# Moving the third value projection behind the first key maximum, with products of zeros around the turned keys

**Trace summary.** The page is one execution under the profiler, slowest core; times in us unless marked ns, Lnnn a source line. Parts: engine busy times, 40 slices in busy tenths (PEclk is TensorE's granted clock), DMA queues, the critical chain, the costliest instruction groups (busy, mean ns, idle before and its releaser), DMA issues.

```text
span 268.5 us, 4528 instructions; the slowest of 8 cores (266.4 to 268.5 us)
## 1 busy us (share of the span) xinstructions
PE 256.1 (95%) x1509; PEld 206.1 (77%) x1509; DVE 218.9 (82%) x621; ACT 158.3 (59%) x391; POOL 164.7 (61%) x118
## 2 busy tenths in 40 slices
PE   8979798989999999999999999999999999999983
PEld 7767575656676778878888888888888888888972
DVE  4987999999777565768888987987988888889476
ACT  2484798878788856637536634643763562655502
POOL 3485400082700592798597597597787959539982
PEclk9997999999999999999999999999999999999999
DMA  4700000011000012220220201202012003200000
GB/s 127 253 2 2 0 0 4 0 16 64 0 2 0 7 74 79 81 78 1 81 73 5 79 11 71 73 7 78 9 71 81 0 1 75 85 0 0 0 2 20
DMA packets 3480, 10.84 MB, mean 40 GB/s; under 512 B 385, under 2 KB 898, under 8 KB 3330
## 3 DMA queue, kind: packets, MB, share of 16 engines
q1 hardware_dynamic: 3312, 10.49, 12.8%
q10 hardware_dynamic: 146, 0.07, 0.1%
HBM read 10.43 MB, written 0.13 MB: 39 GB/s over the span
## 4 chain that ended last, share of the span: by engine, by line
PE 70%; DVE 15%; POOL 8%; issue 3%; ACT 2%; DMA 1%; POOLq 0%; DVEq 0%
PE psum L872 14%; PE psum L874 14%; PE psum L873 14%; PE psum L1000 8%; DVE max_pad L1280 6%; PE psum L1087 5%; PE psum L1070 5%; PE psum L891 3%; PE psum L940 3%; POOL p_sum L436 2%; POOL wo_lo L390 2%; POOL part L419 1%; DMA x_all<-in_x 1%; PE psum L857 1%; POOL p_sum L439 1%
## 5 line engine op out<-in xcount | busy, mean ns | idle before, releaser
L628 ACT ACTIVATE prod<-psum,gates 128x128 f32<-128x128 f32 x192 | 54.8, 371 | 50.7 <-PE psum L874 50.7
L1305 DVE SCALAR_TENSOR_TENSOR v_f<-psum,gates,v_f 128x128 f32<-128x128 f32 x256 | 69.6, 343 | 6.0 <-PE psum L874 6.0
L872 PE MATMUL psum<-wv_hi,x_hi 128*128 128x512 f32 x128 | 56.1, 438 | 0.0
L874 PE MATMUL psum<-wv_lo,x_hi 128*128 128x512 f32 x128 | 50.5, 394 | 0.0
L873 PE MATMUL psum<-wv_hi,x_lo 128*128 128x512 f32 x128 | 50.4, 394 | 0.0
L1280 DVE TENSOR_REDUCE max_pad<-psum 128x1 f32<-128x1024 f32 x32 | 38.0, 1217 | 5.6 <-PE psum L891 5.4
L673 ACT ACTIVATE prob<-psum 128x512 f32<-128x512 f32 x64 | 34.6, 607 | 6.9 <-PE psum L1087 6.4
L1303 DVE TENSOR_SCALAR v_f<-psum,gates 128x128 f32<-128x128 f32 x64 | 19.5, 347 | 21.5 <-PE psum L874 20.9
L419 POOL TENSOR_TENSOR part<-prod 128x768 f32<-128x768 f32 x16 | 29.5, 1843 | 7.6 <-ACT prod L628 7.5
L385 POOL TENSOR_TENSOR wv_lo<-raw_v,wv_hi 128x1024 fp32r<-128x1024 f32 x8 | 19.2, 2395 | 23.8 <-ACT wv_hi L591 18.1
L436 POOL TENSOR_TENSOR p_sum<-prob 128x1024 f32<-128x1024 f32 x8 | 19.0, 2380 | 21.3 <-ACT prob L695 15.9
(11 more groups left out here) (169 smaller groups left out, 484.3 us busy)
## 6 DMA issues: line engine op xcount, KB each, us to landing
raw_v<-in_wv SPq DMA_DIRECT2D x8, 512.0 KB, 3.9
raw_o<-in_wo SPq DMA_DIRECT2D x7, 512.0 KB, 3.9
wqk_s<-in_wqk SPq DMA_DIRECT2D x1, 1024.0 KB, 5.8
x_all<-in_x SPq DMA_DIRECT2D x2, 256.0 KB, 3.6
raw_v<-in_wo SPq DMA_DIRECT2D x1, 512.0 KB, 5.9
w_in_s<-in_w_in SPq DMA_DIRECT2D x1, 256.0 KB, 4.5
out<-acc SPq DMA_DIRECT2D x1, 128.0 KB, 1.7
rest_s<-in_rest_in SPq DMA_DIRECT2D x1, 69.0 KB, 1.8
```

Source lines behind the costliest of these rows:

```text
L628: ins = act.activation(prod[:, t, e, :], bank[:, e * P:(e + 1) * P], ACT.Copy, scale=gates[:, col:col + 1])
L872: pe.matmul(bank, l_hi, r_hi, start=True, stop=False)
L874: return pe.matmul(bank, l_hi, r_lo, start=False, stop=True)
L1305: ins = dve.scalar_tensor_tensor(out=outs[side], in0=src, scalar=g, in1=outs[side], op0=ALU.mult, op1=ALU.add)
```

**Timings so far.**

| What | Value |
| --- | --- |
| time of the profiled execution | 270.25 us |
| span of core 1 (slowest) | 268.5 us |
| TensorE busy on core 1 | 256.1 us (95%) |
| VectorE busy on core 1 | 218.9 us (82%) |
| granted TensorE clock on core 1, 18 to 20 us | 0.97 |
| granted TensorE clock on core 1, 20 to 22 us | 0.50 |
| granted TensorE clock on core 1, 22 to 24 us | 0.68 |
| granted TensorE clock on core 4, 20 to 24 us | 1.00 |

**Reference program.**

```python
xn = _layernorm(x, axis=-1)                       # (2, 1024, 128)
# layer 1: 16 heads of 8, rotary keys and queries, softmax over 1024 keys
q = proj(wq, bq); k = proj(wk, bk); v = proj(wv, bv)
q = q * cos + rotate_half(q) * sin
k = k * cos + rotate_half(k) * sin
attn = softmax(q @ k.T / sqrt(8)); out1 = (attn @ v) @ wo.T + bo
# layer 2: 8 heads of 128, 8 experts, top-2 gates from sigmoid(xn @ sel.T)
gate_v = _get_sel_gate(xn, sel_v_w, rs); gate_o = _get_sel_gate(xn, sel_o_w, rs)
v = einsum('bshep,bshe->bhsp', einsum('bsd,hedp->bshep', xn, v_w), gate_v)
out = x + out1 + layer2
```

**Modification.** The third projection ("I", 4) leaves the front and stands between the first and the second key maximum; the fourth, ("I", 6), which stood there, stands behind the second. ScalarE's copy of the third projection moves with it. Behind the first turned half of group 0's keys TensorE does two products of zeros, and behind the second half three, into the first key-maximum buffer; ahead of them it waits for the third read of the projected keys, which lie in the same banks. The rotation of three banks now counts four fills in the front and not five.

```diff
-    before = [maxima[0], ("I", 6), maxima[1], maxima[2], ("F", 0), maxima[3], maxima[4], ("F", 1), maxima[5],
+    before = [maxima[0], ("I", 4), maxima[1], ("I", 6), maxima[2], ("F", 0), maxima[3], maxima[4], ("F", 1), maxima[5],
...
-FRONT = [("I", 0), ("I", 2), ("I", 4), ("K", 0, 0), ("K", 0, 1)]
+FRONT = [("I", 0), ("I", 2), ("K", 0, 0), ("K", 0, 1)]
...
         for k in range(2):
             move_keys(0, k)
-        move_projected(4)
...
         project_values(0)
         project_values(2)
-        project_values(4)
         keep_warm(2)
...
         turn_keys(0, 0)
+        pe.wait_ge(k_read, 3)
+        keep_warm(2, d_at(0))
         turn_keys(0, 1)
+        keep_warm(3, d_at(0))
```

**Estimate beforehand.** VectorE was taken to set the pace from the query spread to the eighth key maximum, waiting only for TensorE's products; 0.7 us by the spans plus up to 0.1 us gave 270.7 - 0.8 = 269.9 us, range 269.3 to 270.7 us.

**Effect.** The edit hardly moved the run time (-0.33%).

The kernel after took 269.84 us against 271.08 us before (medians of 19 runs each on one chip). The ratio to before is 0.9967, with a 95% interval of 0.9956 to 0.9978: faster by 0.33%. The two medians themselves lie 1.24 us apart, which is 0.46%. In some executions the four cores of one die run at a lower granted clock and the time is longer, as in one of the 19 runs after (301.31 us, mean clocks of 0.81 to 0.82) and in all runs on the second chip of the experiments; the ratios leave such runs out. The profiled execution took 268.91 us.

The account below looks back on a forecast made before the run.

Parts of the forecast that it names:

- main step: Around the first key maximum: zeros fill most of two TensorE pauses, the clock holds, slowest core gains 0.7 us.
- On a core with a full clock little moves: Head of the kernel: first maximum still waits for the keys' second half, one projection still lies between the first two maxima.
- the bank count has one fill less: Bank rotation: second half of the keys starts without the second projection's copy, perhaps 0.1 us, unless the zeros eat it.
- The clock was expected to hold on all cores: Pauses around the turned keys' second half: five products of zeros fill most of both, so no core's clock falls.
- The price of the fallen clock: Fallen clock costs core 1 1.21 us at the first maximum, much won back later; 0.7 us by the spans.
- The fourth projection ahead of the third maximum: Between second and third key maximum: the projection now precedes the third, but VectorE's 1.15 us per maximum covers it.
- The strongest way to the other side: New pause ahead of the turned keys: clock still falls on some cores, zeros and projection delay 0.5 us, giving 271.2 us.

**Why the prediction was right in the sum and wrong in its main step.**

The prediction gave 269.9 us, in a range of 269.3 to 270.7 us; 269.84 us was measured, 0.33% under before (0.22% to 0.44%). The sum was met, but its main step failed: the gain was put down to the clock, and a core with a full clock was given almost none.

The main cause of the measured outcome is the place of the third projection in the count by which the PSUM banks are freed: the first product of a key maximum no longer waits for ScalarE's 0.48 us copy of it. The projection stood ahead of the turned keys in that count, while ScalarE copied it behind them, so the product waited for both. With the projection taken out of the front, the product comes 1.61 us after the start of VectorE's spread of the queries and not 2.16 us, on every core; 0.38 us of this is the copy, and 0.17 us is that the second half of the keys is turned sooner, by the same count. With the projection moved and no zeros the ratio to before was 0.9977 (0.9965 to 0.9989). With the zeros added to the old order it was 0.9992 (0.9973 to 1.0012), that is no measurable gain, and the product still came after 2.16 us. With the projection left ahead of the product, but put behind the turned keys in the count, the product came after 1.55 us without any zeros.

The steps, one by one:

- "On a core with a full clock little moves: the first maximum still waits for the second half of the keys." This step failed. Such a core gains 0.55 us at the first product and 0.49 us at the turning of the second group's maxima (26.25 to 25.76 us after the start of the spread). The profile's releaser, VectorE's spread, and 0.39 us marked as issue on core 1 in the chain behind it covered a wait for a count. The copy that ended it stood in the timeline of before: on core 4 it ended at 18.97 us, and the product started at 19.08.
- That the bank count has one fill less was seen, but only for the start of the second half of the keys, and sized at 0.1 us. There it was worth 0.17 us, and 0.23 us without the zeros. The same count stood in the product's own wait, for the other 0.38 us.
- The clock was expected to hold on all cores. In two profiled executions of the kernel after, on two chips, it held at this place on 16 of 16 cores and up to 50 us on 15 of 16, against 4 of 8 before. It does not hold everywhere: in the 18 runs of the kernel after that the ratio rests on, 33 of 144 spans stand beside a mean clock of 0.995 or less, where the four cores of before that fell had 0.994 and the cores that did not fall, in both profiles, 0.996 or more. These 33 average 268.0 us and the others 266.8 us, and in 15 of the 18 runs such a core is the slowest. So in most runs the core that sets the time had lost the clock after all.
- The price of the fallen clock was taken from the spans of two cores, 0.7 us. The two were not equal behind the head: the one with the full clock had a 0.7 us wait of TensorE for VectorE's xo later on, the other had none. Up to the turning of the second group's maxima the cores that fell took 27.43 to 27.68 us for 26.25 us, so the fall cost 1.2 to 1.4 us there. This term was mis-sized, and with the missed term both errors go the same way: between the slowest cores of the two profiles the head became 1.80 us faster (27.55 to 25.75 us). What brought the sum back near 0.8 us was no part of the prediction: the slowest core after has that later wait, and the stretch with it took 0.82 us more than on the slowest core of before. The sum came out by luck.
- The fourth projection ahead of the third maximum was said to be covered by VectorE's 1.15 us. Nearly: from the first maximum to the first turned maxima it takes 9.31 us for 9.21 us on cores with a full clock, 0.1 us lost.
- The strongest way to the other side was a new pause ahead of the turned keys, with the clock falling behind it. The pause did open, 0.86 us for 0.16 us, yet the clock held behind it on all 16 profiled cores up to 24 us, and three more products of zeros there brought no shown gain. The zeros themselves cost the product 0.06 us (1.61 against 1.55 us with the move alone).

How much of the 0.33% the zeros add to the move stays open. With them 1 of 16 profiled cores loses the clock before 50 us, with the move alone 11 of 16, and such a core arrives 1.3 to 1.6 us later at the turning of the second group's maxima. But the ratios 0.9967 and 0.9977 come from two chips and their intervals overlap. Two comparisons within one chip point the same way: the move with eight products of zeros took 279.68 us against 279.92 us for the move alone, and on four cores of another chip the mean span was 272.1 us with the five zeros and 272.6 us without, for 272.9 us before (standard error 0.15 us each). By the latter the zeros would be worth at least as much as the move itself, though only together with it; neither settles it. Also open is why some cores have the later 0.7 us wait for xo and others not, which gives part of the head's gain back.

**What to carry to other kernels.**

Where buffers are freed through one counter, a wait for the n-th release waits for every release ahead of it in the count, in whatever order the freeing engine works: number the buffers in that engine's order, or keep work that it does last out of the count of work that is needed first. When a profile shows "issue", or a releaser that finished well before the start, look for the instruction that ended just before it on another engine, 0.1 us here. And compare one distance between two events on every core before comparing spans: here it was the same on all eight cores to 0.02 us, while the spans hid it behind the clock and a later wait.

**What the runs showed of the hardware.**

Zeros in a pause can postpone a fall of the clock without preventing it. With the zeros added to the old order, no core fell to half between 16 and 24 us, but four of eight did at 29.6 to 31.0 us, behind the pause ahead of the first turned maxima (1.53 us on one of them), and that cost them 1.4 to 1.6 us, where the fall near 20 us had cost 1.2 to 1.4 us. The granted clock of a core that falls within the first 50 us is 0.5, the 1.2 GHz level, for 3.4 us in each trace.

The chips of the experiments gave 10 us more for the same kernel. What their traces show different is the clock: from 112 to 155 us on, depending on the core, the granted clock on all cores alternates between full and 0.81. This stretch of core 4 with the move alone is at 0.81, and TensorE is busy throughout.

```profile
132.00:147.00 15.00, 15.00 (x64) 12.70 (x63) 10.51 (x37) 5.08 (x18) 11.75 (x9) 0.81 0.11 35
```

On the chip of the result the same stretch of core 2 after ran at full clock, with 79 products for 64, and 64/79 is 0.81:

```profile
132.00:147.00 15.00, 15.00 (x79) 12.77 (x78) 12.42 (x45) 7.31 (x22) 13.12 (x11) 1.00 0.13 35
```

The Trainium skill's page "TensorE: Matmul & The Clock Gate", Part 1, describes a peak-current limiter that takes a die to 13/16 of the clock once a third core of it starts dense products, and holds it there while the load lasts. The 0.81 agrees with that level. Two things differ: in the traces of the experiments the clock goes back to full in between, and on the chip of the result, where TensorE was busy for 96% of the span on core 2 after, only one of 19 runs of the kernel after had a mean clock under 0.989.
